# A graph attention layer on eight cores: score weights made on VectorE, own rows staged in the result tile, and projected values taken up in another order

## The chip, the cores and the metric

The kernel runs on all 8 cores of one Trainium2 chip. The metric is the device time in microseconds (us) of the slowest core. The engines are called by their names in the profile: PE (TensorE, matmul; PEld is its weight load), DVE (VectorE), ACT (ScalarE), POOL (GpSimd) and SP (SyncE, which here issues every DMA).

## The reference, cut to what matters

```python
N, IN_F, H, DH = 6144, 512, 8, 64
h = (x @ W.T + b).reshape(N, H, DH).transpose(1, 0, 2)
a = einsum('hnd,hdk->hnk', h, aw)                    # two scores per node and head
scores = leaky_relu(a[:, :, 0][:, :, None] + a[:, :, 1][:, None, :], 0.2)
p = softmax(where(adj > 0, scores, -1e9), axis=2)
p = where(adj > 0, p, 0)
out = einsum('hij,hjd->hid', p, h).transpose(1, 0, 2).reshape(N, H * DH)
return layernorm(x + out)                            # eps 1e-5
```

x is 6144x512 float32, adj 6144x6144 int32 (sparse), W 512x512, aw 8x64x2.

## The kernel before, in words

Each core owns 768 rows of the result (six blocks of 128) and needs all 6144 nodes as columns, in 48 tiles of 128. Its adjacency columns are loaded as 48 int32 tiles of 128x768 (raw, 384 KB each) and turned by ACT into float8 masks. The work has three stages.

Front. SP loads x, transposed, in 48 tiles of 256 KB into a ring of XS = 8 places (x_in). Each x tile is split in two float16 parts: ACT makes the leading part (lead_x, L511), and POOL makes the rest (rest_x, L836) for three tiles of four, DVE for the fourth (L615). A place in the ring comes free when the rest is made, and SP issues the loads in order, so one late rest holds back all later loads. PE scores every tile (score_tile, L361 and L363: 8 short matmuls), with weights wa_parts that are W times aw. Those weights are made first, by PE from w_n, a second copy of W in natural order (make_score_weights, L342 and L345), and DVE splits them (L672, L675). FIRST = 2 tiles are projected (project_tile, L379: 12 matmuls of 128x512, a tile times W in split float16) ahead of the scores, 13 more between them (PROJECTS_AT), 15 in all (EARLY). ACT takes each out of PSUM (take_h, L519). DVE reads every score (take_score, L619) and takes the largest |x| of every two tiles (top_x, L610). At the end DVE scales all scores and adds the bias' score (L698), takes the largest, and PE and DVE spread it (find_tops, arguments). ACT then makes exponentials.

Head 0 and the late projections. LATE = 33 steps j. In each PE projects tile EARLY + j and then multiplies for head 0 as many tiles as attended_by(j) allows (attend, L427 and L429: 12 matmuls), from step 8 on, 45 by the end. The values of a tile go through DVE (scale_values, L645, into a ring y of four places), ACT (lead_values, L523), and POOL (rest_values, L841). An early tile is read from place, a late one from its PSUM bank, which the projection two steps later needs again. Each value belongs to a step: the tables VALUES_AT and values_of_step give one new tile in steps 0 to 3 and 19 on, and two (one early, one late) in steps 4 to 18. A word (128x768) is the numerator of a softmax tile: DVE makes it in one instruction (make_word, L660), or ACT in two (excess L483, lift L489) and POOL in one (mask_word, L831). POOL_TILES says which tiles go by ACT and POOL: twelve of head 0. In every step ACT also makes masks (masks_by(j), two a step), each of which waits for its raw tile. A core's own six row blocks of x are loaded into sums, given the bias by DVE (add_bias, L651) and stored in DRAM (x_biased), one after the other: SP loads block k after raw tile 6 + 6k (L304) and stores it after raw tile 10 + 6k (L308), and DVE adds the bias at step 2 + 3k. All of x_biased is read into res at the end of the stage.

Heads 1 to 7. DVE, ACT and POOL make words without a break, PE multiplies them, and at the end the rows are normalised and stored.

Each engine runs its list in order, written by hand; semaphores tie the lists together. The place of an instruction in its list is therefore also what it can hold up.

## Time and profile before

| | us |
|---|---|
| median of 3 runs | 426.62 |
| the runs | 424.9, 426.62, 439.66 |
| the profiled execution: its time | 425.32 |
| its span on the slowest core (core 2) | 423.5 |
| the spans of all cores | 414.0 to 423.5 |
| busy on core 2: PE, DVE, ACT, POOL | 362.2, 342.3, 345.6, 324.9 |

The profile's rows are of one execution, on core 2, in us from the start of its span. A timeline row gives start, length, engine, line of the kernel and operation, output and inputs, how many instructions (x7), and in brackets how long the engine was idle before it and who released it. 1.8 us of the time lie outside the span.

### The profile page before, as it was taken

Reading aid. Unit: us, or ns where it says so; the run is one execution under the profiler, and the core shown is the slowest. Engines: PE = TensorE matmul, PEld = TensorE weight load, DVE = VectorE, ACT = ScalarE, POOL = GpSimd, SP = SyncE. Lnnn points to the kernel's source line nnn. Section 1 sums busy time; section 2 is a strip of 40 time slices with the busy share of each in tenths; the row PEclk is TensorE's granted clock in tenths of the full one; section 3 lists DMA queues with packets and bytes.
Section 4 is the critical chain, followed back from the end, with each engine's and each line's share of the span. In section 5 each row is a group of like instructions: output and inputs, shape, how many; then the busy total and the mean of one; then the engine's idle time right before and its main releaser. Section 6 shows DMA issues by size and latency. Waiting matters only on the chain.

```text
span 423.5 us, 12917 instructions; the slowest of 8 cores (414.0 to 423.5 us)
## 1 busy us (share of the span) xinstructions
PE 362.2 (86%) x5617; PEld 280.4 (66%) x5617; DVE 342.3 (81%) x469; ACT 345.6 (82%) x468; POOL 324.9 (77%) x266
## 2 busy tenths in 40 slices
PE   3699999994979969999888988889989889798780
PEld 1465555441545535555778978889889889797780
DVE  2348898773889854443999999999999999999965
ACT  4326676777777989854899999999999999999953
POOL 1336988054666887766699999999999999999971
PEclk9769999997999989999999999999999999999987
DMA  7774999879978776000501001001001010000003
GB/s 199 245 155 138 227 267 201 246 202 251 242 205 243 233 235 227 39 0 2 188 3 40 3 2 41 2 3 40 2 8 36 2 40 4 2 3 2 3 2 149
DMA packets 20248, 43.75 MB, mean 103 GB/s; under 512 B 2736, under 2 KB 2784, under 8 KB 20192
## 3 DMA queue, kind: packets, MB, share of 16 engines
q1 hardware_dynamic: 20192, 42.93, 36.3%
q8 instruction: 44, 0.72, 0.7%
q14 instruction: 12, 0.10, 0.1%
HBM read 39.75 MB, written 3.17 MB: 101 GB/s over the span
## 4 chain that ended last, share of the span: by engine, by line
ACT 49%; PE 17%; DMA 12%; POOL 7%; DVE 6%; issue 6%; SPq 1%; POOLq 0%; DVEq 0%; ACTq 0%
ACT word L483 22%; ACT word L489 18%; PE acc L379 12%; POOL word L831 5%; ACT mask L473 3%; DMA x_in<-x_t_dram 3%; DMA place<-w_n_dram 3%; DMA sums<-x_dram 3%; DMA raw<-adj_t_dram 2%; DVE word L660 2%; DVE y L645 2%; PE acc L427 2%; ACT place L523 2%; PE s_ps L342 2%; DMA x_biased_dram<-sums 2%
## 5 line engine op out<-in xcount | busy, mean ns | idle before, releaser
L660 DVE SCALAR_TENSOR_TENSOR word<-s_ps,r_word,mask 128x768 f32<-128x768 f32 x255 | 238.7, 1017 | 0.0
L427 PE MATMUL acc<-place,word 128*128 128x130 f16 x2304 | 211.0, 221 | 26.2 <-POOL word L831 24.1
L427 PEld LDWEIGHTS acc<-place,word 128*128 128x128 bf16 x2304 | 202.1, 98 | 34.9 <-POOL word L831 29.4
L831 POOL TENSOR_TENSOR word<-word,mask 128x768 f32<-128x768 f32 x129 | 198.7, 1572 | 16.4 <-ACT word L489 14.9
L429 PE MATMUL acc<-place,word 128*128 128x65 f16 x2304 | 208.9, 193 | 0.1
L429 PEld LDWEIGHTS acc<-place,word 128*128 128x128 f16 x2304 | 202.1, 98 | 3.0
L379 PE MATMUL acc<-w_parts,place 128*128 128x512 f16 x576 | 138.8, 394 | 19.2 <-DVE y L645 12.5
L489 ACT ACTIVATE word<-word,r_word 128x768 f32<-128x768 f32 x129 | 122.4, 956 | 0.4
L483 ACT ACTIVATE word<-s_sb,neg_r_word 128x768 f32<-128x768 f32 x129 | 122.6, 957 | 0.0
L379 PEld LDWEIGHTS acc<-w_parts,place 128*128 128x128 f16 x576 | 55.0, 101 | 83.5 <-issue 22.0
L841 POOL TENSOR_TENSOR place<-y,place 128x512 f16<-128x512 f32 x48 | 55.8, 1177 | 40.0 <-ACT place L523 39.9
L836 POOL TENSOR_TENSOR place<-x_in,place 128x512 f16<-128x512 f32 x36 | 42.9, 1221 | 28.7 <-ACT place L511 28.7
L473 ACT ACTIVATE mask<-raw,step 128x768 fp8e4<-128x768 int32 x48 | 42.9, 924 | 7.9 <-DMA raw<-adj_t_dram 7.8
L523 ACT ACTIVATE place<-y 128x512 f16<-128x512 f32 x48 | 28.7, 621 | 20.8 <-DVE y L645 20.8
L645 DVE TENSOR_TENSOR y<-acc,scaled_g 128x512 f32<-128x512 f32 x33 | 22.4, 685 | 24.9 <-PE acc L379 24.9
L511 ACT ACTIVATE place<-x_in 128x512 f16<-128x512 f32 x48 | 28.7, 625 | 16.8 <-DMA x_in<-x_t_dram 16.5
L610 DVE TENSOR_REDUCE x_max<-place 128x2 f32<-128x1024 f16 x24 | 29.0, 1209 | 7.7 <-ACT place L511 7.7
L519 ACT ACTIVATE place<-acc 128x512 f32<-128x512 f32 x15 | 8.9, 592 | 16.6 <-PE acc L379 8.4
L651 DVE TENSOR_TENSOR sums<-sums,bias_row 128x512 f32<-128x512 f32 x6 | 5.2, 871 | 16.7 <-DMA sums<-x_dram 16.7
L615 DVE TENSOR_TENSOR place<-x_in,place 128x512 f16<-128x512 f32 x12 | 11.6, 963 | 4.2 <-ACT place L511 4.2
L645 DVE TENSOR_TENSOR y<-place,scaled_g 128x512 f32<-128x512 f32 x15 | 13.4, 891 | 1.1 <-POOL place L841 1.1
L361 PEld LDWEIGHTS s_ps<-wa_parts,place 128*128 128x128 f16 x192 | 11.2, 96 | 3.9 <-POOL place L836 2.0
(88 smaller groups left out, 150.2 us busy)
## 6 DMA issues: line engine op xcount, KB each, us to landing
raw<-adj_t_dram SPq DMA_DIRECT2D x48, 384.0 KB, 5.4
x_in<-x_t_dram SPq DMA_DIRECT2D x48, 256.0 KB, 5.6
s_sb<-s_rows_dram SPq DMA_DIRECT2D x7, 384.0 KB, 3.5
sums<-x_dram SPq DMA_DIRECT2D x6, 256.0 KB, 5.9
x_biased_dram<-sums SPq DMA_DIRECT2D x6, 256.0 KB, 4.6
res<-x_biased_dram SPq DMA_DIRECT2D x1, 1536.0 KB, 7.6
out_dram<-res SPq DMA_DIRECT2D x6, 256.0 KB, 2.3
place<-w_t_dram SPq DMA_DIRECT2D x4, 256.0 KB, 5.0
```

The source lines that it names most:

```text
L379: last = nc.tensor.matmul(ps_h[i], x[:, x_part, kb, :], w_parts[:, w_part, kb, :], start=kb == 0 and x_part + w_part == 0, stop=kb == KB - ...
L427: nc.tensor.matmul(out, hi[:, i * P:(i + 1) * P], v, start=m == 0 and place == 0, stop=False, skip_group_check=True)
L429: last = nc.tensor.matmul(out[:, COL:PAIR], lo[:, i * P:(i + 1) * P], v[:, 0:COL], start=False, stop=True, skip_group_check=True)
L473: nc.scalar.activation(mask[:, VALUES_AT[i], :], raw[:, i % RAW, :], ACT.Sigmoid, bias=step[:, 0:1], scale=2 * HALF_STEP, saturate=False). ...
L483: nc.scalar.activation(word[:, slot_of(n), :], s_sb[:, h % 2, :], ACT.Relu, bias=neg_r_word[:, tile_at(h, m), h:h + 1]).then_inc(excess_se ...
L489: nc.scalar.activation(out, out, ACT.Identity, bias=r_word[:, tile_at(h, m), h:h + 1]).then_inc(maxed, 1)
L523: nc.scalar.activation(values(VALUES_AT[m])[:, :, 0:DH], y[:, m % YS, :, :], ACT.Copy).then_inc(leads_split, 1)
L645: nc.vector.tensor_tensor(y[:, m % YS, :, :], own, scaled_g[:, i, :].unsqueeze(2).broadcast_to([P, HEADS, DH]), ALU.mult).then_inc(scaled, 1)
L660: nc.vector.scalar_tensor_tensor(out=word[:, slot_of(n), :], in0=s_ps[h % 2][:, 0:ROWS], scalar=r_word[:, k, h:h + 1], in1=mask[:, k, :], ...
L831: nc.gpsimd.tensor_tensor(tile, tile, mask[:, tile_at(h, m), :], ALU.mult).then_inc(pool_words, 1)
L836: nc.gpsimd.tensor_tensor(x[:, 1, :, :], x_in[:, i % XS, :, :], x[:, 0, :, :], ALU.subtract).then_inc(x_split, 1)
L841: nc.gpsimd.tensor_tensor(own[:, :, COL:COL + DH], y[:, m % YS, :, :], own[:, :, 0:DH], ALU.subtract).then_inc(rests_split, 1)
```

## The change

1. w_n is no longer loaded, and neither are the small tables aw_sb and b_col. A row of aw (2x512 floats), broadcast to all partitions (512 KB in SBUF), is loaded between the first x tile and W. DVE multiplies it with each of the four blocks of w_t (weigh, 128x1024) and sums over each head (sum_weights), and makes wa_parts from that. The scores' bias is made likewise, by one product and one sum, after the last score.
2. The bound on |h| needs column sums of |W|. They come from PE (sum_sizes: four matmuls with ones) over |w_parts|, which ACT makes (128x2048). DVE takes their top from PSUM bank 3; the projection of tile 3 waits for that (size_topped).
3. While W loads, PE multiplies ones by ones 16 times (WARMING), and the result is not used. FIRST is 3, so EARLY is 16 and LATE is 32.
4. Values: an early tile joins a step every 27/16 steps from step 4 to 29, next to the late tile of each step. The attends of head 0 start at step 6 and are spread evenly, 45 over 26 steps. Masks come 7 in 4 steps. Head 0 has fourteen tiles by ACT and POOL instead of twelve.
5. Own rows: blocks go through two places in res (its last two blocks). SP loads them after raw tiles 26, 28, 36, 38, 44 and 46. Ahead of the third and the fifth load SP stores the two blocks before, and waits until both have landed. DVE adds the bias in steps 18, 19, 23, 24, 28, 29. The last two blocks stay in res, and the load of res at the end brings four.
6. load_words(h) waits for one more placement.

```diff
-TWELVE = (17, 20, 23, 26, 29, 31, 34, 36, 39, 41, 44, 46)
+FOURTEEN = (3, 7, 11, 15, 19, 22, 25, 28, 31, 34, 37, 40, 43, 46)
-FIRST = 2
+FIRST = 3
+EARLY_STEPS = tuple(LEADING + 27 * i // EARLY for i in range(EARLY))
+VALUES_OF = tuple((EARLY + j,) + tuple(i for i in range(EARLY) if EARLY_STEPS[i] == j) for j in range(LATE))
-TAKES_FIRST, TAKES_AFTER = 7, 5
+TAKES_FIRST, TAKES_AFTER = 11, 5
-ATTENDS_FROM, ATTENDS_FAST, ATTENDS_UNTIL = 8, 19, 45
-WORDS_AHEAD = 7
+ATTENDS_FROM, ATTENDS_UNTIL = 6, 45
+WORDS_AHEAD = 6
-OWN_LOADED_AT = tuple(range(6, 6 + 6 * RT, 6))
-OWN_STORED_AT = tuple(range(10, 10 + 6 * RT, 6))
-BIASED_AT = tuple(range(2, 2 + 3 * RT, 3))
+OWN_AFTER = (26, 28, 36, 38, 44, 46)
+BIASED_AT = (18, 19, 23, 24, 28, 29)
+OWN_SLOTS = 2
+WARMING = 16
 def attended_by(j):
-    if j < ATTENDS_FAST:
-        return 2 * (j + 1 - ATTENDS_FROM)
-    fast = 2 * (ATTENDS_FAST - ATTENDS_FROM)
-    return fast + (ATTENDS_UNTIL - fast) * (j + 1 - ATTENDS_FAST) // (LATE - ATTENDS_FAST)
+    return ATTENDS_UNTIL * (j + 1 - ATTENDS_FROM) // (LATE - ATTENDS_FROM)
 def masks_by(j):
-    return min(TILES, MASKS_FIRST + 1 + 2 * j)
+    return min(TILES, MASKS_FIRST + 1 + 7 * j // 4)
-    def own_rows():
-        return sums[:, :, :].rearrange("p t c -> p (t c)")[:, 0:F_OUT]
+    def own_rows(k):
+        return res[:, RT - OWN_SLOTS + k % OWN_SLOTS, :]
...
+            def store_own(k):
+                sp.wait_ge(biased, k + 1)
+                sp.dma_start(t["x_biased"][k * P:(k + 1) * P, :], own_rows(k)).then_inc(own_stored, 16)
+            def load_own(k):
+                if k >= OWN_SLOTS:
+                    if k % OWN_SLOTS == 0:
+                        for own in range(k - OWN_SLOTS, k):
+                            store_own(own)
+                    sp.wait_ge(own_stored, 16 * (k // OWN_SLOTS * OWN_SLOTS))
+                sp.dma_start(own_rows(k), t["x"][k * P:(k + 1) * P, :]).then_inc(own_loaded[k % OWN_SLOTS], 16)
             load_x(0)
+            sp.dma_start(aw_row[:, :, :], t["aw"].unsqueeze(0).broadcast_to([P, 2, F_OUT])).then_inc(aw_loaded, 16)
-            sp.dma_start(w_n, t["w_n"].rearrange("(b f) k -> f b k", f=P)).then_inc(wn_loaded, 16)
...
-            project_tile(0)
-            make_score_weights()
-            for i in range(1, FIRST):
+            pe.wait_ge(zeros_set, 1)
+            for _ in range(WARMING):
+                nc.tensor.matmul(s_ps[0][:, 0:4 * P], ones[:, 0:P], ones[:, :], start=True, stop=True)
+            for i in range(FIRST):
                 project_tile(i)
-            pe.wait_ge(wa_split, 2)
+            sum_sizes()
+            pe.wait_ge(wa_split, 1)
             for k in range(TILES):
                 score_tile(k)
+                if k == PROJECTS_AT[0]:
+                    pe.wait_ge(size_topped, 1)
...
+            def weigh(kb):
+                dve.wait_ge(wt_loaded[kb], 16)
+                if kb >= 2:
+                    dve.wait_ge(wa_made, kb - 1)
+                nc.vector.tensor_tensor(products[kb % 2].rearrange("p w h d -> p w (h d)"), w_t[:, kb, :].unsqueeze(1).broadcast_to([P, 2, F_OUT]),
+                                        aw_row[:, :, :], ALU.mult).then_inc(multiplied, 1)
+            def sum_weights(kb):
+                dve.wait_ge(multiplied, kb + 1)
+                nc.vector.tensor_reduce(wa[:, kb, :, :], products[kb % 2], AX.X, ALU.add).then_inc(wa_made, 1)
```

DVE's list in the front, from the split of W to the point where PE may project in its score loop. place holds W (w_t) and the x parts, y the products. Before:

```order
L666 SCALAR_TENSOR_TENSOR w_parts<-place,w_parts 128x512 x4
L610 TENSOR_REDUCE x_max<-place 128x2
L615 TENSOR_TENSOR place<-x_in,place 128x512
L610 TENSOR_REDUCE x_max<-place 128x2
L672 TENSOR_SCALAR wa_parts<-s_ps 128x4x16
L673 COPY ba_row<-s_ps 128x16
L675 SCALAR_TENSOR_TENSOR wa_parts<-s_ps,wa_parts 128x4x16
```

And after it, from the last of the four pairs of product (L689) and sum (L694) on:

```order
L689 TENSOR_TENSOR y<-place,aw_row 128x1024
L694 TENSOR_REDUCE wa<-y 128x16
L706 TENSOR_SCALAR wa_parts<-wa 128x4x16
L708 SCALAR_TENSOR_TENSOR wa_parts<-wa,wa_parts 128x4x16
L636 TENSOR_TENSOR place<-x_in,place 128x512
L631 TENSOR_REDUCE x_max<-place 128x2 x2
L640 TENSOR_REDUCE score<-s_ps 128x16
L631 TENSOR_REDUCE x_max<-place 128x2
L640 TENSOR_REDUCE score<-s_ps 128x16
L636 TENSOR_TENSOR place<-x_in,place 128x512
L631 TENSOR_REDUCE x_max<-place 128x2
L719 TENSOR_REDUCE spare<-acc 128x1
```

Eight instructions of 1024 elements now stand between the split of W and the first rest (tile 3), and the first two tops and the first rest have moved behind the weights. L719 is what the first projection inside PE's score loop waits for.

SP's list around the own rows. raw is an adjacency tile; before, a block goes through sums:

```order
L285 DMA raw<-adj_t_dram 128x768 x7
L304 DMA sums<-x_dram 128x512
L285 DMA raw<-adj_t_dram 128x768 x4
L308 DMA x_biased_dram<-sums 128x512
L285 DMA raw<-adj_t_dram 128x768 x2
```

After the change, where the first two blocks are stored, from raw tile 29 on:

```order
L301 DMA raw<-adj_t_dram 128x768 x8
L305 DMA x_biased_dram<-res 128x512 x2
L314 DMA res<-x_dram 128x512
L301 DMA raw<-adj_t_dram 128x768 x2
L314 DMA res<-x_dram 128x512
L301 DMA raw<-adj_t_dram 128x768 x6
```

Before, a store stands between raw tiles and the next load of a block comes later; now two stores and a load stand together between raw tile 36 and raw tile 37, and the load waits for both stores.

DVE's list at the end of the front, after the change (score is all scores, ba_row the bias' score):

```order
L640 TENSOR_REDUCE score<-s_ps 128x16 x4
L734 TENSOR_TENSOR y<-bias_row,aw_row 128x1024
L737 TENSOR_REDUCE ba_row<-y 128x16
L740 SCALAR_TENSOR_TENSOR score<-score,ba_row 128x768
L745 TENSOR_REDUCE part_max<-score 128x8
```

Before, the scaling (L698) follows the last score directly; L734 and L737 are new between them.

## Rows read from the trace of the kernel before

**Rows 1.** The page: TensorE clock granted, in tenths, 40 slices of 10.6 us

```profile
PEclk9769999997999989999999999999999999999987
```

**Rows 2.** All cores: span and mean granted clock

```profile
core 0: 414.0 us, clock 0.981
...
core 2: 423.5 us, clock 0.961
```

**Rows 3.** Window 203:401: PE, PEld, DVE, ACT, POOL busy (count), clock, DMA share, GB/s

```profile
203.00:401.00 198.00, 174.69 (x3876) 169.45 (x3876) 197.66 (x221) 198.00 (x243) 191.81 (x142) 1.00 0.07 22
```

**Rows 4.** Timeline of all engines, 0 to 34 us

```profile
9.33 0.69 DVE L666 SCALAR_TENSOR_TENSOR w_parts<-place,w_parts 128x512 f16<-128x512 f32 x1 [0.30 <-ACT w_parts L536]
...
20.50 1.21 DVE L610 TENSOR_REDUCE x_max<-place 128x2 f32<-128x1024 f16 x1
...
30.13 2.75 PE L379 MATMUL acc<-w_parts,place 128*128 128x512 f16 x12
...
33.93 2.75 PE L379 MATMUL acc<-w_parts,place 128*128 128x512 f16 x12
```

**Rows 5.** Timeline of PE, score loop

```profile
37.32 2.75 PE L379 MATMUL acc<-w_parts,place 128*128 128x512 f16 x12
...
44.25 2.75 PE L379 MATMUL acc<-w_parts,place 128*128 128x512 f16 x12
```

**Rows 6.** Timeline of PE, late stage

```profile
78.74 10.53 PE L379 MATMUL acc<-w_parts,place 128*128 128x512 f16 x48
...
104.09 4.36 PE L379 MATMUL acc<-w_parts,place 128*128 128x512 f16 x12 [5.95 <-DVE y L645]
108.28 0.22 PE L427 MATMUL acc<-place,word 128*128 128x130 f16 x1
...
109.33 2.76 PE L379 MATMUL acc<-w_parts,place 128*128 128x512 f16 x12
```

**Rows 7.** Timeline of DVE, 75 to 203 us

```profile
75.76 0.96 DVE L698 SCALAR_TENSOR_TENSOR score<-score,ba_row 128x768 f32<-128x768 f32 x1
...
90.42 0.68 DVE L625 TENSOR_SCALAR r_arg<-r_expo 128x384 f32<-128x384 f32 x1
...
93.68 0.36 DVE L744 TENSOR_SCALAR neg_r_word<-r_word 128x384 f32<-128x384 f32 x1
...
102.05 0.69 DVE L651 TENSOR_TENSOR sums<-sums,bias_row 128x512 f32<-128x512 f32 x1 [6.80 <-DMA sums<-x_dram]
...
105.06 6.56 DVE L660 SCALAR_TENSOR_TENSOR word<-s_ps,r_word,mask 128x768 f32<-128x768 f32 x7
...
202.15 10.26 DVE L660 SCALAR_TENSOR_TENSOR word<-s_ps,r_word,mask 128x768 f32<-128x768 f32 x11
```

**Rows 8.** Chain that ended last: the last projection

```profile
198.92 2.61 PE acc L379 x12
```

**Rows 9.** The page, costliest groups: busy us, mean ns of one, idle before

```profile
L836 POOL TENSOR_TENSOR place<-x_in,place 128x512 f16<-128x512 f32 x36 | 42.9, 1221 | 28.7 <-ACT place L511 28.7
...
L645 DVE TENSOR_TENSOR y<-acc,scaled_g 128x512 f32<-128x512 f32 x33 | 22.4, 685 | 24.9 <-PE acc L379 24.9
...
L651 DVE TENSOR_TENSOR sums<-sums,bias_row 128x512 f32<-128x512 f32 x6 | 5.2, 871 | 16.7 <-DMA sums<-x_dram 16.7
```

**Rows 10.** Timeline of ACT, late stage

```profile
98.81 1.13 ACT L523 ACTIVATE place<-y 128x512 f16<-128x512 f32 x2
...
202.92 1.75 ACT L483 ACTIVATE word<-s_sb,neg_r_word 128x768 f32<-128x768 f32 x2
```

**Rows 11.** Sources L308 and L285: DMAs and their time to landing

```profile
L308 SPq DMA_DIRECT2D x_biased_dram<-sums x6: 327/379/432, 90.5 to 153.6; - x6
...
DMA to landing us min/median/max: 3.9/4.6/6.6
...
L285 SPq DMA_DIRECT2D raw<-adj_t_dram x48: 327/328/2776, 66.5 to 165.3; - x48
...
DMA to landing us min/median/max: 3.4/5.4/13.2
```

More of the change, by code:

```diff
@@ L36 @@
 LEADING = PS_H
[L38 to L39 removed]
+EARLY_STEPS = tuple(LEADING + 27 * i // EARLY for i in range(EARLY))
+VALUES_OF = tuple((EARLY + j,) + tuple(i for i in range(EARLY) if EARLY_STEPS[i] == j) for j in range(LATE))
+VALUES_AT = tuple(i for step in VALUES_OF for i in step)
 PLACE_OF = tuple(VALUES_AT.index(k) for k in range(TILES))
@@ L89, in values_of_step @@
 def values_of_step(j):
-    if j < LEADING:
-        return range(j, j + 1)
-    if j < LEADING + EARLY:
-        return range(2 * j - LEADING, 2 * j - LEADING + 2)
-    return range(j + EARLY, j + EARLY + 1)
+    first = sum(len(step) for step in VALUES_OF[:j])
+    return range(first, first + len(VALUES_OF[j]))
 def attended_by(j):
@@ L203, in attend_block @@
     STAGE = -(-KB * F_OUT // (HEADS * COL))
-    WT_AT, WN_AT = TILES - 2 * STAGE, TILES - STAGE
+    WT_AT = TILES - STAGE
     flat = place[:, :, :].rearrange("p t c -> p (t c)")
     w_t = flat[:, WT_AT * HEADS * COL:WT_AT * HEADS * COL + KB * F_OUT].rearrange("p (b f) -> p b f", b=KB)
-    w_n = flat[:, WN_AT * HEADS * COL:WN_AT * HEADS * COL + FB * F_IN].rearrange("p (b k) -> p b k", b=FB)
+    products = [y[:, 2 * k:2 * k + 2, :, :] for k in range(2)]
     def x_parts(i):
@@ L335, in _, with sum_sizes @@
         def _(pe):
[L336 to L339 removed]
+            def sum_sizes():
+                pe.wait_ge(w_sized, 1)
                 for kb in range(KB):
[L341 to L347 removed]
+                    last = nc.tensor.matmul(ps_sizes, ones[:, 0:P], w_size[:, kb, :], start=kb == 0, stop=kb == KB - 1)
+                last.then_inc(sizes_summed, 1)
             def wait_x(i):
```

145 lines of the change are left out of this document (76 added, 69 removed).

## The prediction

> **What bounds the kernel now.** I read the spans of the cores first: the slowest, core 2, has 423.5 us, the fastest 414.0 [rows 2]. The profiled time is 425.32, so 1.8 us lie around the span; the median of the runs is 426.62, 0.3% above it, and my sum is made against 425.32.
>
> Then the windows by stage. From 203 to 401 us DVE is busy for 197.66 of 198 us and ACT for 198.00, and PE for 174.69 [rows 3]. Heads 1 to 7 are bound by the making of words, and the change touches nothing there: the tables for heads 1 to 7 are the same. DVE enters head 1 at 202.15 [rows 7], straight after the last late projection, which ends at 198.92 + 2.61 = 201.5 [rows 8]. What follows, 423.5 - 201.5 = 222.0 us, should stay as it is. So the question is when the last late projection ends, and every microsecond there is a microsecond of the time.
>
> Ahead of it PE is the engine to follow. In the score loop one period of 7 tiles with two projections goes from 37.32 to 44.25, 6.93 us [rows 5]; two projections are 5.2 of them, so a score tile is 0.25. From the projection at 33.93 (tile step 6) [rows 4] to DVE's scaling of the scores at 75.76 [rows 7] are 41.8 us. At PE's pace 39 tile steps take 38.6, the last projection 2.75 and two more tiles 0.5, together 41.9: the loop already runs at PE's pace, and an earlier x tile brings nothing.
>
> In the late stage PE isn't full. DVE waits 6.80 us for an own row block and takes it at 102.05; its first words come only at 105.06 [rows 7], and PE waits 5.95 us for a value ahead of 104.09 and then runs its projection in 4.36 us instead of 2.76 [rows 6]. The granted clock shows that second loss: it dips to 7 tenths in the slice from 95 to 106 us, as in the second and third slices of the span, after PE had stood still [rows 1]. From the end of that projection (108.28) to 201.5 are 93.2 us. The work in them: two attends take 109.33 - 108.28 = 1.05, so 0.52 each [rows 6], and there are 24 projections of 2.6 and 43 attends, 62.4 + 22.4 = 84.8. So 8.4 us are unfilled, and DVE's waits for own rows, 16.7 us in all [rows 9], are the obvious cause.
>
> **The change, part by part: the front.** w_n (1 MB) goes and 512 KB of aw come ahead of W. Raw tiles of 384 KB, four in flight, land in 5.4 us each [rows 11], 1.35 us a tile, so 512 KB delay W by some 1.8 us. DVE's split of W, which ends at 10.0 [rows 4], then ends at 11.8. Behind it stand four products and four sums of 1024 elements. A sum is priced by the top of 1024 elements, 1.2 us [rows 4]. A product of two SBUF inputs is not in the trace at that size. Its lower bound is the same 1.2. The bias addition, half as long and with two SBUF inputs too, takes 0.87 on average [rows 9], so 1.6 with one start-up instead of two. The upper bound is 1.2 plus one whole POOL rest of 1.2 [rows 9]. I take 1.6, as the nearest operation. That makes 4 x 2.8 = 11.2, and two splits of 64 elements, set at 0.5: the weights are ready at 23.5.
>
> The page SBUF — State Buffer of the Trainium skill (SBUF: two separate sides) says that a DVE operation with two SBUF inputs and a POOL operation that reads SBUF exclude each other for their whole length. The mean of 0.87 against 0.69 for the single row at 102.05 fits a partial loss; the full rule is a rival below.
>
> Then, in DVE's order: two rests and the top of the sizes (512 elements, 0.7 each, as a value from PSUM [rows 9]), four tops (1.2 each) and two takes of 32 elements (set at 0.2 each), 7.3 us. PE may project at tile step 3 from 30.8, say 31, where before it did so at 30.13 [rows 4]. It will have waited since its first four score tiles at 24, so I price this projection like the one after the wait at 104.09, 4.4 us, and three score tiles 0.75: tile step 6 at 36.2 instead of 33.93, 2.3 later. The warming does not help there, since PE stands still in between. |W| on ACT (2048 elements, some 2 us) hides: the x loads are ahead. The rest of tile 3 is made at 24.2, and SP can't load tile 11 before; I cost it at nothing, since PE needs tile 11 only after 40. If the loads fell behind all the same, each tile would add 1 us.
>
> After the last score DVE makes the bias' score, a product and a sum, 2.8 us, on the path: everything behind the tops waits for it. So the second late projection, at 78.74 [rows 6], comes at 78.7 + 2.3 + 2.8 = 83.8. In return one projection more is done: 32 late ones remain.
>
> **The late stage.** Four projections (10.5 us for four [rows 6]) end at 94.3. DVE takes two values (0.6 each in a series), makes the column factors (90.42 to 94.04, 3.6 us [rows 7]) and two values of step 5: 100.3. ACT leads and copies the score words, 0.6 + 0.8 (both instructions of its usual size [rows 10]): 101.8. Five words at 6.56 / 7 = 0.94 [rows 7] and a value: 107.2. PE's projection 8 then runs from 107.3 to 110.0, against 108.28 before, with three attends done against none. No own row stands before step 18 any more, but the column factors and the words do.
>
> From there to the last projection's end: 23 projections and 40 attends, 59.8 + 20.8 = 80.6. ACT has 32 masks and twelve words in two instructions, each 0.83 to 0.9 [rows 10], 37 leads of 0.57, and small copies of some 4.5 us: 27.5 + 20.5 + 21.1 + 4.5 = 73.6. So PE bounds, by less than a tenth.
>
> Unfilled time: the own rows. SP stores blocks 0 and 1 after raw tile 36, which needs DVE's bias of step 19. With t the end of projection 19: two values and a bias 2.2, issues 0.8, the store lands 3.9 after its issue [rows 11], two more issues 0.8, and raw tile 37 lands at the least 3.4 later [rows 11]: t + 10.7. ACT wants it in step 20, at t + 6.2, and is 4.5 us late. The same comes again in step 24 (stores of blocks 2 and 3, raw tile 45): ACT gets it 10.6 us after that projection, and makes a mask and the two halves of word 37 (2.5), POOL 1.6 (its 1.2 for 512 elements [rows 9], half as much again less the start-up): 14.7. PE wants word 37 in step 27, three steps of 3.5 and one attend later, at 11.0. That is a wait of 3.7 us. The rows bound it: nothing if the masks' lead of several tiles covers it, and 16.2 if the store takes 6.6 and the raw tile 13.2 [rows 11]. I take 3.7, as the low landings belong to an empty queue, which this is. Another 1.3 for small waits of ACT and DVE for each other makes 5.0 unfilled, instead of 8.4.
>
> By DMA: Bandwidth & Descriptors of the Trainium skill (Anatomy of one DMA) a DMA costs about 2.0 us beside its bytes, most of it the write receipt; for 256 KB that is an estimate of 2.6, and the wait of PE would be 2.4 instead of 3.7. The trace, 3.9 at the least, decides.
>
> Sum: the last projection ends at 110.0 + 80.6 + 5.0 = 195.6 instead of 201.5, 5.9 earlier. In parts: +1.7 until projection 8, -4.2 of PE's work after it (a projection and three attends), -3.4 of waits. 425.3 - 5.9 = 419.4.
>
> **The rivals.** (a) All waits go. Products cost 1.2, the clock stays up at tile step 3, and own rows and small waits vanish: -1.6 and -0.4 (the bias' product), -1.7, -3.7, -1.3, so 410.7. For it: core 0 needed 414.0 with shorter waits [rows 2]. Against it: two of the waits are written into SP's list.
>
> (b) The port. Each of the four products waits for a whole POOL rest and costs 2.4 instead of 1.6: 3.2 more, 422.6. POOL makes rests all through this time, which speaks for it; the bias addition's mean speaks against it. It is the skill's rule of above, taken in full.
>
> (c) The stores of own rows starve the masks, and the kernel is slower than before. The place is SP between raw tiles 36 and 37, and 44 and 45. If the stores take 6.6 and the raw tile 8.3, half way between its ends, PE waits 3.7 + 2.7 + 4.9 = 11.3: 427.0. It decides from a wait of 9.6 on. For it: own loads had DVE waiting 6.80 [rows 7]. Against it: then there were raw tiles in the queue.
>
> (d) The change does not do what it says: late waits stay 8.4 though own rows are gone, since ACT is near PE: 422.8.
>
> **How the numbers follow.** The forecast has 0.42, (a) 0.30, (b) 0.08, (c) 0.10, (d) 0.10. The range from 409 to 428 takes in (a) and (c). A measurement of this kernel tells about 2% from no change, and 2% below the median is 418.1. Faster by over 2% is (a) and the lower part of the forecast: 0.39. Slower by over 2% would be over 435, only the far end of (c): 0.03. The rest is 0.58.
>
> **What would show it.** DVE's top of the sizes should end near 31 and its bias product stand between the last score and the scaling, with 2.8 us. The first words should come near 102, projection 8 end near 110, the last projection near 195.6, and DVE be full from there. The products' length decides between the forecast and (b); ACT's waits for raw tiles 37 and 45 between it and (c). The prediction is wrong if the score loop gets faster than 6.93 us a period, if the stage behind the last projection is no longer 222 us, or if PE in the late stage waits for something else than named.

## The result: slower by 2.4%, and the profile after

| | before | after |
|---|---|---|
| median of 4 runs, us | 425.76 | 435.57 |
| the runs | 424.61 to 439.66 | 435.11 to 437.05 |
| ratio, with its 95% interval | | 1.024 [1.0198, 1.0283] |
| the profiled execution: its time | 425.32 | 435.85 |
| its span on the slowest core | 423.5 (core 2) | 433.8 (core 6) |

The forecast was 419.4 with a range from 409 to 428. The time lies 16.2 us above the one and outside the other. The interval of the ratio is clear of no change, and its lower end lies just under 2%. One disturbed run of before (439.66) is in its list and not in the ratio.

The spans of all cores answer to [rows 2], and the window behind the last projection to [rows 3]:

```profile
core 1: 422.2 us, clock 0.978
...
core 6: 433.8 us, clock 0.958
```

```profile
211.00:411.00 200.00, 176.59 (x3890) 171.41 (x3888) 198.91 (x222) 198.39 (x243) 191.38 (x141) 0.99 0.06 20
```

The last projection ends at 210.8, and the window starts there. DVE and ACT are full in it as before, 198.9 and 198.4 of 200 us, so the difference is made ahead of it. I follow it through the lists of the engines, first DVE:

```profile
11.76 1.22 DVE L689 TENSOR_TENSOR y<-place,aw_row 128x1024 f32<-128x1024 f32 x1
...
14.14 2.04 DVE L689 TENSOR_TENSOR y<-place,aw_row 128x1024 f32<-128x1024 f32 x1
...
23.91 0.89 DVE L706 TENSOR_SCALAR wa_parts<-wa 128x64 f16<-128x64 f32 x1
...
30.88 0.68 DVE L719 TENSOR_REDUCE spare<-acc 128x1 f32<-128x512 f32 x1
...
77.68 1.22 DVE L734 TENSOR_TENSOR y<-bias_row,aw_row 128x1024 f32<-128x1024 f32 x1
...
80.19 0.96 DVE L740 SCALAR_TENSOR_TENSOR score<-score,ba_row 128x768 f32<-128x768 f32 x1
...
103.67 4.71 DVE L681 SCALAR_TENSOR_TENSOR word<-s_ps,r_word,mask 128x768 f32<-128x768 f32 x5 [1.81 <-ACT s_sb L513]
...
149.29 0.68 DVE L672 TENSOR_TENSOR res<-res,bias_row 128x512 f32<-128x512 f32 x1
...
153.65 0.71 DVE L672 TENSOR_TENSOR res<-res,bias_row 128x512 f32<-128x512 f32 x1
...
203.53 0.69 DVE L666 TENSOR_TENSOR y<-acc,scaled_g 128x512 f32<-128x512 f32 x1 [6.55 <-PE acc L394]
...
210.80 0.69 DVE L666 TENSOR_TENSOR y<-acc,scaled_g 128x512 f32<-128x512 f32 x1 [2.02 <-PE acc L394]
```

Up to the scaling at 80.19 (forecast: 80.9) everything stands where it was put. The first words come 1.8 us late, and at the end DVE waits 6.55 us for a projection. PE shows what happens in between; this answers to [rows 5, 6]:

```profile
31.61 4.80 PE L394 MATMUL acc<-w_parts,place 128*128 128x512 f16 x12 [5.45 <-DVE spare L719]
...
36.85 2.75 PE L394 MATMUL acc<-w_parts,place 128*128 128x512 f16 x12
...
83.02 12.22 PE L394 MATMUL acc<-w_parts,place 128*128 128x512 f16 x48
...
104.83 0.27 PE L446 MATMUL acc<-place,word 128*128 128x130 f16 x1 [3.64 <-DVE word L681]
...
105.78 3.58 PE L394 MATMUL acc<-w_parts,place 128*128 128x512 f16 x12
...
110.23 2.76 PE L394 MATMUL acc<-w_parts,place 128*128 128x512 f16 x12
...
167.20 0.22 PE L446 MATMUL acc<-place,word 128*128 128x130 f16 x1 [2.69 <-POOL place L884]
...
197.56 0.27 PE L446 MATMUL acc<-place,word 128*128 128x130 f16 x1 [3.85 <-POOL place L884]
...
198.51 4.98 PE L394 MATMUL acc<-w_parts,place 128*128 128x512 f16 x12
```

Projection 8 ends at 110.23 + 2.6 = 112.8, where 110.0 was forecast. The last one ends at 210.8, as DVE's value of it starts then; the forecast was 195.6. So 98.0 us lie between the two, for work that takes 80.6: 17.4 us unfilled, where I had 5.0. The stops are new in kind: PE waits for POOL's rest of a value (L884), and after the last stop a projection takes 4.98 us instead of 2.76. The page's row of the granted clock, in 40 slices of 10.8 us, shows 6 tenths in two places. The one from 22 to 33 us stands in [rows 1] too. The one from 195 to 206 us is new: [rows 1] has 9 tenths there.

```profile
PEclk9968999898999999996999999998999999999987
```

What is behind the late stops stands in SP's list:

```profile
132.91 16.11 SPq L301 DMA_DIRECT2D raw<-adj_t_dram  x8
150.00 4.72 SPq L305 DMA_DIRECT2D x_biased_dram<-res  x2
156.43 0.33 SPq L314 DMA_DIRECT2D res<-x_dram  x1
156.81 0.91 SPq L301 DMA_DIRECT2D raw<-adj_t_dram  x2
...
158.24 13.45 SPq L301 DMA_DIRECT2D raw<-adj_t_dram  x6
172.76 5.27 SPq L305 DMA_DIRECT2D x_biased_dram<-res  x2
179.76 0.33 SPq L314 DMA_DIRECT2D res<-x_dram  x1
180.13 0.91 SPq L301 DMA_DIRECT2D raw<-adj_t_dram  x2
```

And in ACT's, which makes the masks from them:

```profile
162.58 0.94 ACT L492 ACTIVATE mask<-raw,step 128x768 fp8e4<-128x768 int32 x1 [3.36 <-DMA raw<-adj_t_dram]
...
185.93 0.94 ACT L492 ACTIVATE mask<-raw,step 128x768 fp8e4<-128x768 int32 x1 [7.71 <-DMA raw<-adj_t_dram]
```

SP has issued raw tile 36 by 149.02. It then waits for DVE's bias additions (149.29 and 153.65 above), stores, waits for the landing, and issues the next load at 156.43: for 7.4 us no load is asked for. The second stop is from 171.69 to 179.76, 8.1 us. After the first ACT waits 3.36, 0.49 and 0.98 us for three tiles, 4.8 in all, and after the second 7.7. Behind a mask in ACT's list stand the leading parts of values and the words' halves, so POOL and then PE come late too. The chain that ended last (start, length, what) goes this way through the first stop, over the value and not over a word, and ends in PE's stop at 167.20:

```profile
153.73 0.64 DVE res L672
154.39 2.02 DMA x_biased_dram<-res
...
157.29 6.69 DMA raw<-adj_t_dram
164.01 0.94 ACT mask L492
164.94 0.53 ACT place L541
165.54 1.13 POOL place L884
```

Behind the second stop it goes over a word first (ACT's L502 and L508, POOL's L874), then over rests of values, to PE's stop at 197.56. The sums over the stretch from 84 to 211 us:

```profile
ACT mask L492 <- DMA raw<-adj_t_dram: 14.2, 6, 7.7
...
PE acc L446 <- POOL place L884: 11.3, 5, 3.9
...
PE acc L446 <- POOL word L874: 2.3, 1, 2.3
```

### The profile page after: what moved, and what is told of

Same layout as the page of the kernel before. It is cut to its first block, busy times and chain, and to the rows that moved or that the text cites. A ratio compares the mean times of both kernels' runs of the same rounds, so it can differ in the third digit from the quotient of the medians.

```text
span 433.8 us, 12905 instructions; the slowest of 8 cores (422.2 to 433.8 us)
## 1 busy us (share of the span) xinstructions
PE 362.2 (83%) x5597; PEld 276.3 (64%) x5597; DVE 355.2 (82%) x476; ACT 351.3 (81%) x481; POOL 331.8 (76%) x276
## 4 chain that ended last, share of the span: by engine, by line
ACT 32%; PE 24%; POOL 21%; DVE 10%; DMA 7%; issue 5%; SPq 1%; POOLq 0%; DVEq 0%; ACTq 0%
PE acc L394 17%; ACT word L502 15%; POOL word L874 14%; ACT word L508 12%; PE acc L446 4%; DMA raw<-adj_t_dram 3%; POOL place L879 3%; PE acc L448 2%; POOL place L884 2%; DMA place<-w_t_dram 2%; DVE y L689 2%; DMA x_in<-x_t_dram 2%; DVE y L666 1%; ACT sums L548 1%; DVE x_max L631 1%
## 5 line engine op out<-in xcount | busy, mean ns | idle before, releaser
L446 PE MATMUL acc<-place,word 128*128 128x130 f16 x2304 | 214.1, 222 | 43.2 <-POOL word L874 27.3
L874 POOL TENSOR_TENSOR word<-word,mask 128x768 f32<-128x768 f32 x131 | 201.9, 1570 | 27.8 <-ACT word L508 26.0
L448 PE MATMUL acc<-place,word 128*128 128x65 f16 x2304 | 211.9, 194 | 0.0
L502 ACT ACTIVATE word<-s_sb,neg_r_word 128x768 f32<-128x768 f32 x131 | 120.3, 923 | 0.9 <-PE acc L448 0.9
L508 ACT ACTIVATE word<-word,r_word 128x768 f32<-128x768 f32 x131 | 120.4, 924 | 0.5
L394 PEld LDWEIGHTS acc<-w_parts,place 128*128 128x128 f16 x576 | 54.8, 101 | 74.2 <-issue 12.2
L884 POOL TENSOR_TENSOR place<-y,place 128x512 f16<-128x512 f32 x48 | 57.0, 1202 | 33.1 <-ACT place L541 33.1
L879 POOL TENSOR_TENSOR place<-x_in,place 128x512 f16<-128x512 f32 x36 | 45.5, 1287 | 27.7 <-ACT place L529 27.7
L376 PE MATMUL s_ps<-wa_parts,place 128*128 128x32 f16 x192 | 11.9, 177 | 5.7 <-DVE wa_parts L708 4.8
L376 PEld LDWEIGHTS s_ps<-wa_parts,place 128*128 128x128 f16 x192 | 11.1, 96 | 7.9 <-DVE wa_parts L708 5.3
```

What stands on the lines that cost most here:

```text
L394: last = nc.tensor.matmul(ps_h[i], x[:, x_part, kb, :], w_parts[:, w_part, kb, :], start=kb == 0 and x_part + w_part == 0, stop=kb == KB - ...
L446: nc.tensor.matmul(out, hi[:, i * P:(i + 1) * P], v, start=m == 0 and place == 0, stop=False, skip_group_check=True)
L448: last = nc.tensor.matmul(out[:, COL:PAIR], lo[:, i * P:(i + 1) * P], v[:, 0:COL], start=False, stop=True, skip_group_check=True)
L502: nc.scalar.activation(word[:, slot_of(n), :], s_sb[:, h % 2, :], ACT.Relu, bias=neg_r_word[:, tile_at(h, m), h:h + 1]).then_inc(excess_se ...
L508: nc.scalar.activation(out, out, ACT.Identity, bias=r_word[:, tile_at(h, m), h:h + 1]).then_inc(maxed, 1)
L874: nc.gpsimd.tensor_tensor(tile, tile, mask[:, tile_at(h, m), :], ALU.mult).then_inc(pool_words, 1)
```

## The experiments

Milestones used below are medians over the eight cores of each profiled execution, in us: when DVE starts scaling the scores, when it starts its first words, and when it ends its last value. The fourth column is the span less the third: the heads 1 to 7 and the end. The change left that stage as it was. The complete kernels without stores (e6, e7, e10, b3) add the bias of four blocks in it.

```
                                       scaling  words  last value  rest
before                                   75.4   104.7    196.6    222.5
after                                    80.2   103.3    209.1    221.8
after, values packed (e1)                79.9   102.5    201.1    222.3
after, no own rows (e2)                  80.5   102.5    198.6    222.2
after, both (e3)                         80.3   102.6    193.7    221.1
after, own rows without stores (e6)      79.3   102.9    198.6    223.9
after, top of the sizes first (e4)       75.8    99.0    203.4    221.0
after, groups of two values (e8)         81.9   105.2    207.1    221.7
after, no warming (e9)                   82.1   105.6    209.1    222.4
packed, no stores, top first (e10)       76.9    99.2    190.5    223.8
before, own rows without stores (b3)     74.8   101.2    190.0    223.7
before, staging of the change (b2)       76.8   102.0    212.8    222.5
```

**First: which part.** Two theories: the new order of the values, and the own rows' stores. The first edit packs the early values as before, two a step from step 4 on:

```diff
-EARLY_STEPS = tuple(LEADING + 27 * i // EARLY for i in range(EARLY))
+EARLY_STEPS = tuple(LEADING + i for i in range(EARLY))
```

> Undoes one part of the change: the sixteen early values are put two a step again (steps 4 to 19) in place of one every 27/16 steps. Own rows, attends and masks stay. Theory L (lead): with the values spread, the group of denominators that an attend needs is finished only one step ahead of it in five places, so PE waits for POOL's values (11.3 us in the changed kernel); packed, the least lead is 3 steps until the last attends. It expects PE's wait for POOL's values under 3 us, and 8 to 12 us less than the changed kernel, some 425. Theory O (own rows): the loss is only ACT's wait for raw tiles behind the stores of own rows, and the lead doesn't matter: expects 433 to 436.

Measured: 429.67, ratio 1.0157 [1.0094, 1.0219]. The last value ends 8.0 us earlier.

The second takes the stores out: blocks 0 to 3 are loaded from x at the end, without the bias. It also loads x blocks 0 and 1 into the two places that keep blocks 4 and 5, the same transfers.

```diff
-                if i in OWN_AFTER:
+                if i in OWN_AFTER[:OWN_SLOTS]:
...
-            sp.dma_start(res[:, 0:RT - OWN_SLOTS, :], t["x_biased"]...
+            sp.dma_start(res[:, 0:RT - OWN_SLOTS, :], t["x"][0:(RT - OWN_SLOTS) * P, :]...
...
-                if j in BIASED_AT:
+                if j in BIASED_AT[:OWN_SLOTS]:
```

> The changed kernel without the staging of four own row blocks: only the two that stay in res are loaded early and get the bias; the other four are loaded straight from x at the end, so the bias of the layer's own rows is left out there. No stores stand between raw tiles any more. Theory O: ACT's waits for raw tiles (14.2 us, 11.6 of them in two places) fall under 3 us, and the time falls by 8 to 10 us to some 426. Theory L: the waits behind the values fall only in part, since with one step of lead they come at every small delay: 3 to 6 us less, 430 to 432.

Measured: 424.95, 1.0033 [0.9996, 1.0071], 10.6 us below the change.

Both edits together:

> Both edits together: early values two a step, and no staging of four own row blocks (their bias is left out). Theory L: if the lead covers ACT's stops, leaving out the own rows brings nothing more on top of the packed values: within 2 us of that kernel. Theory O: equal to the kernel without own rows alone, packing brings nothing. If both causes add up it is 3 or more below either.

Measured: 420.11, 0.9905 [0.9873, 0.9938]. ACT's wait for raw tiles is gone from the waits of its late stage, and PE's for POOL's rests with it:

```profile
ACT mask L492 <- DMA raw<-adj_t_dram: 1.3, 2, 0.9
```

On this chip the stores cost 9.6 us with packed values (429.67 - 420.11), and the spread values 4.8 without stores (424.95 - 420.11). With the other part in place the stores cost 10.6 and the spread values 5.9. Both losses are real, and they nearly add. With values packed and stores in place, PE's long stop has another releaser, a word by POOL, behind the same late mask:

```profile
174.79 0.22 PE L446 MATMUL acc<-place,word 128*128 128x130 f16 x1 [4.18 <-POOL word L874]
```

The next kernel moves the top of the sizes in front of DVE's other work, right after the first rest (the lines of rest_x(7), the takes and the tops behind it):

```diff
             rest_x(3)
+            dve.wait_ge(sizes_summed, 1)
+            nc.vector.tensor_reduce(spare[:, :], ps_sizes, AX.X, ALU.max).then_inc(size_topped, 1)
-            top_x(0)
```

> The changed kernel, but DVE takes the top of the sizes right after the first rest, ahead of the tops of x; nothing else is moved. In the changed kernel PE waits 5.5 us for it at its first projection in the score loop (31.61) and then runs it in 4.80 us. Theory F (this wait is a loss that reaches the end): the projection starts near 26.5, its wait is under 1 us, the last score comes 4 to 6 us earlier, and the time falls as much, to 430 or 431. Rival: the score loop is held by the x loads (tile 11 can't be loaded before the rest of tile 3) and gets back to the same end: less than 2 us.

Measured: 431.24, 1.0197 [1.0137, 1.0256]. PE's waiting projection starts at 26.99 instead of 31.61 and the scaling at 75.8 instead of 80.2. The last value ends at 203.4, 5.7 earlier than after. The front's delay does reach the end.

**Second: own rows and the bias, on the old kernel and the new.** First, before without own rows: all six blocks are loaded from x, and the bias is left out.

```diff
-                if i in OWN_LOADED_AT:
...
-                if i in OWN_STORED_AT:
...
-            sp.dma_start(res[:, :, :], t["x_biased"]...
+            sp.dma_start(res[:, :, :], t["x"]...
```

> The kernel before, without its staging of own rows: no loads, stores and bias additions of own row blocks in the late stage; all of x's own rows are loaded at the end, and their bias is left out. It measures what the own rows cost before the change. My prediction took them for the obvious cause of 8.4 us of unfilled PE time. If that holds: 6 to 9 us less than before, ratio 0.980 to 0.986. Rival: the waits of DVE for own rows (16.7 us) lie beside ACT's masks and raw tiles, and only the first one (6.8 us) reaches PE: 2 to 4 us less.

Measured: 418.45, 0.9823 [0.9764, 0.9882]. By the ratio before lost about 7.5 us to its own rows (5.0 to 10.1 by the interval), by the medians 6.0, and its last value ends 5.0 us later than here.

Then the bias' score made inside the score loop (product after take 30), with its row loaded after x tile 24:

```diff
+                if k == BIAS_AT:
+                    dve.wait_ge(bias_loaded, 16)
+                    nc.vector.tensor_tensor(products[0]..., bias_row..., aw_row[:, :, :], ALU.mult)
...
+                if i == 24:
+                    sp.dma_start(bias_row[:, :], t["b"].broadcast_to([P, F_OUT])).then_inc(bias_loaded, 16)
```

> The changed kernel, with the product and the sum for the bias' score moved from behind the last score into the score loop (steps 30 and 31), and the bias row loaded after x tile 24. Theory B (what stands behind the last score is on the path in full): the scaling starts 2.5 us earlier after the last score and the time falls by 2 to 3 us, to 432.5 to 433.5. Rival: DVE is so full in the loop that the 2.4 us come back there, or ACT's tables and the raw tiles hold the start of the late stage: under 1 us.

Measured: 439.66, 1.031 [1.0238, 1.0382]: no gain. The scaling came at 83.2 us, where the change has 80.2 and e6, on the same chip, 79.3. The rival of the expectation is seen in part: DVE is so full in the loop that PE now waits for its scores, 2.7 us on the slowest core from 30 to 90 us, which it does not do in the changed kernel:

```profile
PE s_ps L378 <- DVE score L642: 2.7, 2, 1.9
```

The other cores have 2.7 to 3.4 us of it. That gives back about the 2.5 us that were to be saved; of the 5.5 us between the 77.7 that a saving would have given and the 83.2, the other 3 stay open. The bias row doesn't explain it by ACT's long wait for an x tile: that wait, of 10.4 us, ended at 30.95, and the row was issued at 45.27.

Own rows complete but without stores: two blocks as in the change, four loaded from x at the end, and their bias added in head 1.

```diff
+                    if h == 1 and k in (18, 22):
+                        dve.wait_ge(res_loaded, 16)
+                        two = res[:, 0:2, :] if k == 18 else res[:, 2:4, :]
+                        nc.vector.tensor_tensor(two, two, bias_row..., ALU.add).then_inc(biased, 1)
```

> The changed kernel with own rows but without stores: the last two blocks are loaded into res after raw tiles 26 and 28 and get the bias in steps 18 and 19; the first four are loaded from x at the end of the late stage, and DVE adds their bias in head 1, in two instructions. It computes all of the layer. The kernel without the staging of own rows took 424.95; DVE's additions (two of 1024 elements, some 2.5 us) come into a stage where DVE has no idle time. Theory O expects 425 to 428, and no wait of ACT for raw tiles over 2 us after 110 us. If DVE's additions cost nothing, since POOL and ACT bound as much: 425.

Measured: 425.92, 1.0036 [1.0005, 1.0066], and the last value ends when it does in e2, so the reading of e2 doesn't hang on what it left out. The additions show in the fourth column, 223.9 instead of 222.2.

Packed values, own rows without stores, top first and the early bias in one kernel:

> Four edits together, nothing left out: early values two a step, own rows without stores (bias in head 1), the top of the sizes first, the bias' product in the loop. If the single effects add up (-5.9, -10.3 with 2 back, -4.3, and 2.5 expected): 435.6 - 21 = 415, ratio to before 0.97 to 0.98. If the late stage is held by ACT's own work once the stops are gone, the front's gains are lost in it: 419 to 421, ratio 0.985 to 0.99.

Measured: 418.81, 0.9848 [0.9779, 0.9918]. The single effects would have given 415. Of the 3.8 us that are missing 2.5 were the early bias', which had gained nothing by itself.

**Third: why do packed values help, and is it the stores by themselves.** An attend also waits for its value's denominator group, which POOL completes only after every fifth value. The first kernel makes the groups of two values:

```diff
-    for m in (2, 7, 12, 17, 22, 27, 32, 37, 41, 44, 46, 47):
+    for m in (2, 4) + tuple(range(6, 48, 2)) + (47,):
```

> The changed kernel with the denominators made after every second value (steps of 2 from value 2 on) in place of every fifth; the order of the values stays spread. The least lead of an attend's group over the attend rises from one step to two, and ACT and POOL get some fifteen small copies more each (0.2 to 0.3 us). Theory L: it is the group of five that makes the spread order late, so PE's wait for POOL's values (11.3 us) falls under 5 us and the time by 2 to 5 us, to 431 to 433. Rival: what matters is that ACT, DVE and POOL have each value one step before its attend, whatever the groups; then the added copies cost what they gain, 435 to 438.

Measured: 434.89, 1.0233 [1.0193, 1.0273]: by the ratio no gain. The trace says more. PE's waits for POOL's rest of a value (L884), 7.4 to 12.7 us from 105 to 211 us on the cores of the changed kernel, are 0.8 at the most on every core. One wait for the copy of a group (L889) has come in their place, behind the second late mask, 4.0 to 7.3 us:

```profile
PE acc L446 <- POOL place L889: 7.3, 1, 7.3
```

From the first words to the last value the cores take 101.6 us at the median, where the change has 105.1. What hides this in the time is a front 1.7 us later (81.9), on a chip where e9 below, with the change's late stage, has 82.1. So the short lead of the groups is behind PE's waits for values. What it costs in time is not settled: the cores of one execution differ by 4 to 8 us in that stretch, and smaller groups also mean more instructions on ACT and POOL.

Without the 16 warming matmuls:

> The changed kernel without the sixteen products of ones while W loads. My prediction gave them no effect on the end, since PE waits until 31 us behind them anyway: within 0.5 us of the changed kernel, though the first projection, 3.15 us with them, should take 4.5 to 5.3 us (5.24 in the kernel before). If the warming reaches the end, 1 to 2 us slower.

Measured: 438.36, 1.031 [1.026, 1.036]. The first three projections then take 10.1 us (with the warming 3.15 for the first and 5.35 for the other two), but PE's projection at tile step 3 starts at the same 31.61 us after the same wait:

```profile
9.39 10.08 PE L394 MATMUL acc<-w_parts,place 128*128 128x512 f16 x36 [9.39 <-DVE w_parts L696]
31.61 2.74 PE L394 MATMUL acc<-w_parts,place 128*128 128x512 f16 x6 [5.46 <-DVE spare L717]
```

The last value ends at 209.1, as after, and the interval overlaps the one of the change (1.0198 to 1.0283), so no effect of the warming on the end is shown. It is 3.5 us above e8 on the same chip; 2.1 of them lie between the first words and the last value (103.7 against 101.6), where the two kernels differ by the groups.

Before with nothing but the change's staging of own rows (its three tables, two places in res, store_own and load_own):

```diff
-OWN_LOADED_AT = tuple(range(6, 6 + 6 * RT, 6))
-OWN_STORED_AT = tuple(range(10, 10 + 6 * RT, 6))
-BIASED_AT = tuple(range(2, 2 + 3 * RT, 3))
+OWN_AFTER = (26, 28, 36, 38, 44, 46)
+BIASED_AT = (18, 19, 23, 24, 28, 29)
+OWN_SLOTS = 2
```

> The kernel before with the own rows staged as in the change (two places in res, loads after raw tiles 26, 28, 36, 38, 44 and 46, two stores ahead of the third and fifth load, bias in steps 18, 19, 23, 24, 28, 29), and nothing else changed. Without own rows that kernel took 418.5. In it masks come two a step, so raw tile 37 is wanted from step 17 on, and SP waits for the bias of step 19 and the stores: ACT stops longer than in the changed kernel, but an attend's values are at least four steps ahead in the middle of the stage. Theory O: the stops reach the end even so, 426 to 434, slower than before. Theory L: the lead covers most of them: 420 to 424.

Measured: 439.79, 1.0346 [1.03, 1.0392]. This one edit costs the old kernel more than the whole change does (3.5% against 2.4%). Its SP, ACT and PE lists:

```profile
123.27 15.70 SPq L286 DMA_DIRECT2D raw<-adj_t_dram  x8
146.14 3.37 SPq L290 DMA_DIRECT2D x_biased_dram<-res  x2
151.36 0.33 SPq L299 DMA_DIRECT2D res<-x_dram  x1
```

```profile
157.42 0.93 ACT L479 ACTIVATE mask<-raw,step 128x768 fp8e4<-128x768 int32 x1 [11.62 <-DMA raw<-adj_t_dram]
182.33 0.93 ACT L479 ACTIVATE mask<-raw,step 128x768 fp8e4<-128x768 int32 x1 [9.98 <-DMA raw<-adj_t_dram]
```

```profile
161.92 0.27 PE L433 MATMUL acc<-place,word 128*128 128x130 f16 x1 [6.05 <-POOL word L837]
...
189.91 0.27 PE L433 MATMUL acc<-place,word 128*128 128x130 f16 x1 [10.54 <-POOL word L837]
```

SP stands from 138.97 to 151.36, 12.4 us. Packed values, four to eight steps ahead of their attend in the middle of the stage, don't cover that.

The three edits that had paid, without the early bias:

> Early values two a step, own rows without stores (bias in head 1) and the top of the sizes first; the bias' product stays behind the last score. It is the combination of four without the one whose own run gained nothing. If the product in the loop cost more than it gave, this one is 1 to 3 us below 418.8, at 416 to 418, ratio 0.975 to 0.985; if not, 419 to 421.

Measured: 420.28, 0.9892 [0.9864, 0.9921]. e7, on another chip, had 0.9848 [0.9779, 0.9918]; the two can't be told apart. The last value ends at 190.5, 3.2 us before e3's; the fourth column, 2.7 higher than e3's, takes most of that back.

**Fourth: the wait for DVE or the wait for the landing.** The bias of the first four blocks is added three steps sooner (two for the second pair), so that SP finds it made when it comes to the stores:

```diff
-BIASED_AT = (18, 19, 23, 24, 28, 29)
+BIASED_AT = (15, 16, 21, 22, 28, 29)
```

> The changed kernel with the bias of own blocks 0 to 3 in steps 15, 16, 21 and 22 in place of 18, 19, 23 and 24; SP's list is the same. In the changed kernel SP has issued raw tile 36 at 149.3, but stores block 0 at 150.0 and block 1 at 154.4, each when DVE's bias is done, and the second lands 2.0 us after. Theory W (SP waits for DVE's steps, not for the stores' landing): with the biases ahead of SP, raw tile 37 is issued some 5 us sooner, ACT's waits for raw tiles (14.2 us) fall under 6 us, and the time falls by 5 to 8 us, to 428 to 431. Theory S (the stores' landing and the load behind them are the delay): 1 to 3 us less.

Measured: 429.4, 1.0162 [1.0117, 1.0207]. The stores go out without a wait now, and the load behind them still waits for their landing:

```profile
149.06 0.91 SPq L305 DMA_DIRECT2D x_biased_dram<-res  x2
154.83 0.33 SPq L314 DMA_DIRECT2D res<-x_dram  x1
```

The same with packed values:

> The same with early values two a step (steps 4 to 19). Packed alone took 5.9 us off, and packing on top of the kernel without own rows 4.8. If the two losses add (the raw tiles' stops and the lead of one step), this one is 4 to 6 us below the kernel with the biases sooner, 423 to 426, at the kernel before. If packing helps only because it covers the stops, it adds under 3 us once they are short.

Measured: 426.5, 1.0081 [1.005, 1.0112]. Packing brings 2.9 us here (4.4 at the last value), less than the 5.9 beside long stops and the 4.8 without stores. The 4 to 6 that were expected if the losses simply add did not come, and the other theory, that packing only covers the stops, doesn't fit e3. How much of packing's gain is cover is open.

The next kernel is before with its own rows kept without stores, complete:

> The kernel before with the own rows without stores (last two blocks loaded after raw tiles 26 and 28, biased in steps 18 and 19, the first four loaded at the end, their bias in head 1), nothing else changed and nothing left out. Without own rows that kernel took 418.45; DVE's additions in head 1 brought 1.0 us to the changed kernel. Theory O: 419 to 421, ratio 0.984 to 0.990, as good as the three edits on the changed kernel. If the loads after raw tiles 26 and 28 disturb a stage with two masks a step, 422 or more.

Measured: 417.4, 0.9887 [0.9849, 0.9925]. Set side by side, how long SP asked for no load around its two pairs of stores (on the slowest core), against how much later the last value ends than in the same kernel without stores (medians of the cores; only e1 and e3 are known to come from one chip):

```
                        SP's two stops      last value, later than
before, staging (b2)    12.4 + 13.8 = 26.2  b3   212.8 - 190.0 = 22.8
after                    7.4 +  8.1 = 15.5  e6   209.1 - 198.6 = 10.5
after, packed (e1)       8.2 +  6.1 = 14.3  e3   201.1 - 193.7 =  7.4
bias sooner (e11)        5.8 +  4.7 = 10.5  e6   202.1 - 198.6 =  3.5
bias sooner, packed      4.9 +  4.9 =  9.8  e3   197.7 - 193.7 =  4.0
```

The loss follows SP's stop: it is 3 to 7 us shorter than the two stops, which what ACT has in hand would cover. Both waits count. With the wait for DVE's step gone (e11) the last value ends 7.0 us earlier, and the wait for the landing that is left still goes with 3.5 to 4.0.

## Why the prediction was wrong, point by point

**The front: its end right, by luck in part.** Top of the sizes 30.88 to 31.6 (forecast 31), projection behind it 4.80 us (4.4), tile step 6 at 36.85 (36.2), scaling at 80.19 (80.9). e4 confirmed that this delay reaches the end. Terms inside missed and cancelled: the products took 1.22 + 3 x 2.04 = 7.3 us, not 6.4, and the two splits 1.1, not 0.5; against that the list from there to the top of the sizes took 6.6, not 7.3, the bias' product 1.22, not 1.6, and PE's loop from tile step 6 to the scaling's product took 40.8 us (36.85 to 77.68), not the 41.8 of before.

**Rival (b), the port: the mechanism was there, its price too high.** A product started while POOL was idle took 1.22 us (11.76, and 77.68), and 2.04 to 2.05 when a POOL rest was under way. The rests paid too: the one begun at 15.06, with the product of 14.14 under way, took 2.14 us, against a median of 1.16. So the rule of the Trainium skill's page SBUF — State Buffer (SBUF: two separate sides), that such operations exclude each other, agrees with this trace. I priced the rival at one whole rest for each product, 2.4; the wait was 0.82, what was left of the rest that had begun before. My 1.6, from the bias addition's mean, was 0.4 too low for three of the four.

**Until projection 8: 112.8 instead of 110.0.** Four projections took 12.2 us, not 10.5. The granted clock is 8 tenths in the slice from 76 to 87 us, and PE had waited 2.08 us for DVE's part_max and 0.37 for the top before them: the price came from a series with the second wait alone, since the bias' product and sum were not on the path there. The words began at 103.67, not 101.8, and PE stood 3.64 us until the first one, since now an attend stands ahead of projection 7.

**After it, the step that failed: 3.7 us for own rows.** The place was right, and so was ACT's first stop (forecast 4.5, measured 4.8), though the terms behind it add up to t + 11.1 and not t + 10.7. The second was 7.7, forecast 4.5. What I had wrong is how a late mask reaches PE. I let it pass by one word in one step, 37, and left three steps of 3.5 to swallow it. The value's way I did not follow at all: lead_values stands behind the masks in ACT's list, and an attend waits for the rest of its value and for its denominator group. I had read the spread of the values as a saving and never counted what lead it leaves. With the change's tables a group is made only one step ahead of an attend in six places (values 18, 23, 28, 33, 38 and 42); packed, it is three or more but for the last (two), and before it was four to eight in the middle. So PE waited 13.6 us for POOL instead of 3.7, and the restart at 198.51 cost 2.2 more. Of the 15.2 us by which the last projection missed its forecast, 12.4 lie behind projection 8 (17.4 unfilled instead of 5.0) and 2.8 ahead of it. By e3 against after, the two parts together are worth 15.4 us at the last value; that this is so near 15.2 is luck, as e3 has no stores at all, where the forecast had left them 3.7.

What each part costs is shown by e1, e2 and e3. That the short lead of the groups is how the spread values lose it is shown in part: in e8, with the smallest lead two steps instead of one, PE's waits for values go, though one longer wait for a group comes in their place and the time stays. Packing also puts the values themselves five to seven steps ahead of their attends in the middle of the stage instead of three to five, and no run holds the two apart.

**The landing: the page was nearer.** I took 3.9 us from a full queue [rows 11] against an estimate of 2.6 by DMA: Bandwidth & Descriptors of the Trainium skill (Anatomy of one DMA). In the changed kernel the stores landed in 2.5 us at the median and 2.0 at the least (3.9 at the most). The page's figure is fitted to transfers issued by GpSimd, and these are issued by SP, so the nearness may be chance. It did not help, because the raw tiles behind them, priced at 3.4, took 5.8: after the first stop tile 37 was issued at 156.81 and its mask began at 162.58, and after the second the mask began at 185.93 for an issue at 180.13.

**Rival (c) was the right mechanism** in the place that it named, with 427.0 as its price and 0.10 as its chance. Its price had the same fault, one way to PE only. With the measured 17.4 us unfilled in place of 5.0 the sum gives 431.8, slower than before. The chance of 0.03 for over 2% slower, and a range ending at 428, rested on that one chain. The prediction's own upper bound for that wait, 16.2, gives 419.4 - 3.7 + 16.2 = 431.9, so the range was narrower than its bounds. Rival (a), that all waits go, was wrong, and so was (d), at least in this: the late waits did not stay, they doubled.

**A reading of the clock** was off, with no effect on the sum: the third slice of [rows 1] has 6 tenths, not 7.

**What was gained is real but small.** Before lost 5 to 10 us to own rows (b1), where I had put 8.4 of unfilled time. Without stores b3 takes 5.3 us off before, and e10 and e7, which keep the rest of the change, end in the same place (0.9892, 0.9848, 0.9887, intervals overlapping). No gain of that rest over the old front and the old order was measured: from the first words to the last value b3 takes 88.8 us and e10 90.7. I did not try other places for the loads, or a second queue for the stores.

**The stage behind** stayed: 221.8 against 222.5 us in the median over the cores.

## What to carry to other kernels

A store in a list that also feeds the pipeline holds up every load behind it for as long as the step that it waits for is away, and for its own landing too where the next load takes its place. Count that stop, compare it with what the consumer has in hand, and take the stores out of that queue's way or do without them. When a late item is followed to the bound engine, follow it by every list it stands in, not by the one that was in mind: here the mask held up values and words both. And a table that spreads work evenly also shortens the lead of whatever waits for a group of it; the lead in steps at its smallest is to be written down before the change is priced.

## What the runs showed of the hardware

A DVE product of two SBUF inputs, 128x1024 float32, took 1.22 us when POOL was idle at its start and 2.04 us when a POOL operation of 128x512 was under way; such an operation took 1.16 us at the median and 2.14 beside the product. A store of 256 KB to DRAM landed 2.0 us after its issue at the least, where SP's queue had stood still before it, and 3.8 to 5.3 us after it where raw tiles had just been issued (e11). A projection behind a stop of PE took 4.80 us after 5.45 us of waiting, 4.98 after 3.85, and 3.58 after 3.64, against 2.76 in a series.
